# GpSimd's constants ahead of its first weight loads, and VectorE's identity copy behind the second statistics group

**Trace summary.** One profiled execution on the slowest core, in us unless ns is written; L12 is line 12 of the kernel. 1 busy time (PEld: TensorE's weight loads), 2 busy tenths in 40 slices (PEclk: granted clock), 3 DMA queues, 4 the chain that ended last, 5 costly groups with the idle time before them and its releaser, 6 DMA issues.

```text
span 2222.9 us, 67946 instructions; the slowest of 8 cores (2210.2 to 2222.9 us)
## 1 busy us (share of the span) xinstructions
PE 1946.0 (88%) x24214; PEld 1159.6 (52%) x24214; DVE 1402.9 (63%) x5022; ACT 2057.2 (93%) x2288; POOL 300.0 (13%) x337
## 2 busy tenths in 40 slices
PE   2879999999899998999899998997778788898886
PEld 2545664566556665566545554455544444454454
DVE  4647766777677776777667776773444467755542
ACT  3679999999999999999999999998999999998998
POOL 0030000000000000000122222221000000022322
PEclk9969999999999999999999999999999999999997
DMA  7491011100011011101500000012000011288985
GB/s 181 138 94 25 14 21 21 21 16 18 16 21 21 16 21 18 21 17 21 49 4 12 7 11 9 7 16 37 12 9 4 26 51 63 66 252 227 257 252 181
DMA packets 131239, 126.24 MB, mean 57 GB/s; under 512 B 90720, under 2 KB 107360, under 8 KB 130912
## 3 DMA queue, kind: packets, MB, share of 16 engines
q1 hardware_dynamic: 79840, 107.21, 16.8%
q0 software_dynamic: 51072, 14.68, 6.8%
HBM read 103.85 MB, written 32.70 MB: 61 GB/s over the span
## 4 chain that ended last, share of the span: by engine, by line
PE 60%; ACT 19%; issue 12%; DVE 5%; DMA 2%; ACTq 0%; DVEq 0%; SPq 0%; POOL 0%; POOLq 0%
PE RG L889 21%; ACT EB L1347 18%; PE PVB L940 11%; PE FB L973 7%; PE FB L1010 5%; PE FB L1020 4%; PE FB L980 4%; PE FB L1004 3%; PE FB L1006 3%; DVE EB L1164 2%; PE RG L868 1%; DMA WS<-g_sp 1%; PE RG L843 1%; DMA MB<-mT 1%; ACT XM L1323 1%
## 5 line engine op out<-in xcount | busy, mean ns | idle before, releaser
L1347 ACT ACTIVATE EB<-RG 128x1024 bf16<-128x1024 f32 (+2 forms) x2176 | 1975.0, 1035 | 95.4 <-PE RG L889 69.1
L1164 DVE SCALAR_TENSOR_TENSOR EB<-EB 128x256 bf16<-128x256 bf16 (+3 forms) x1904 | 735.9, 435 | 182.0 <-ACT EB L1347 180.2
L889 PE MATMUL RG<-QT,KTb 64*128 64x256 bf16 (+1 forms) x2688 | 240.0, 275 | 75.9 <-ACT EB L1347 67.2
L940 PEld LDWEIGHTS PVB<-VAb,EB 128*128 128x128 bf16 x5216 | 203.7, 98 | 126.9 <-issue 104.2
L889 PE MATMUL RG<-QT,KTa 64*128 64x256 bf16 (+1 forms) x2176 | 210.9, 274 | 61.4 <-ACT EB L1347 56.0
L706 POOL TENSOR_SCALAR_AFFINE_SELECT MT<-EB 128x512 bf16<-128x512 bf16 x128 | 102.2, 799 | 1163.1 <-ACT EB L1347 1106.4
L940 PE MATMUL PVB<-VAb,EB 128*128 128x65 bf16 (+1 forms) x5216 | 247.1, 188 | 12.7 <-issue 4.5
L973 PE MATMUL FB<-xnT,WS 128*128 128x512 bf16 x896 | 246.1, 385 | 4.1 <-DVE XM L1241 1.9
L940 PEld LDWEIGHTS PVB<-VAa,EB 128*128 128x128 bf16 x4224 | 178.2, 99 | 124.0 <-issue 101.7
L1004 PE MATMUL FB<-XM,EW 128*128 128x256 bf16 x1024 | 238.8, 272 | 0.0
L1006 PE MATMUL FB<-XM,EW 128*128 128x256 bf16 x1024 | 238.6, 272 | 0.0
(11 more groups left out here) (132 smaller groups left out, 1742.3 us busy)
## 6 DMA issues: line engine op xcount, KB each, us to landing
EW<-x SPq DMA_DIRECT2D x32, 512.0 KB, 6.6
XM<-wT SPq DMA_DIRECT2D x32, 512.0 KB, 6.2
MB<-mT SPq DMA_DIRECT2D x16, 512.0 KB, 4.2
g_sp<-EW SPq DMA_DIRECT2D x32, 256.0 KB, 4.4
s_sp<-S SPq DMA_DIRECT2D x112, 64.0 KB, 1.7
KTa<-x SPq DMA_DIRECT2D x16, 448.0 KB, 7.0
VAa<-s_sp SPq DMA_DIRECT2D x32, 224.0 KB, 7.3
WS<-g_sp SPq DMA_DIRECT2D x32, 224.0 KB, 7.4
```

Of the source, the lines that this page charges most:

```text
L889: mm = e.matmul(bank[:, h * 512 + c0:h * 512 + c0 + w], sta[64 * h:64 * h + 64, s0:s0 + 128], mov[64 * h:64 * h + 64, m0:m0 + w], start=Tr ...
L940: mm = e.matmul(s.PVB[:, o:o + w], sta, V[:, v0:v0 + w], start=(first and y == 0), stop=(end and y + 1 == len(todo)), skip_group_check=True)
L1164: op = e.scalar_tensor_tensor(a, a, 1.0, b, ALU.mult, ALU.add, accum_out=s.PART[:, col:col + 1])
L1347: e.activation(s.unit_cols(u, s.eb(u)), s.unit_cols(u, s.RG[u % 3][:, :]), AF.Exp, scale=(SC_FFN if x.kind == "F" else SC_MAIN)).then_inc( ...
```

**Old kernel.**

| | us |
|---|---|
| median of 3 runs | 2222.8 (2219.93 to 2231.31) |
| the profiled execution's own time | 2224.49 |
| its span, slowest core (core 1) | 2222.9 |
| spans of the 8 cores | 2210.2 to 2222.9 |
| ScalarE busy | 2057.2 (93%) |
| TensorE busy | 1946.0 (88%) |
| VectorE busy | 1402.9 (63%) |
| GpSimd busy | 300.0 (13%) |

**Task.**

```python
xn = _layernorm(x, axis=-1)
s = attn(xn, Wq, Wk, Wv)     # 16 heads of 64; softmax over all keys,
                             # then alpha set to 0 above the diagonal
g = _silu(ffn(xn, ...))      # route: logits = normed(xn) @ normed(sim) - sigmoid(gates)
                             # q,k,v: per-expert projections to 128, summed over the mask
                             # causal attention of width 128, per-expert output projection
x = x + s * g
```

**Change tried.** The three weight loads move from ahead of GpSimd's constants to behind the signal `g_init`. VectorE's wait for `g_init` and its copy to `idf` move from ahead of the first group of statistics to behind the second group, ahead of the wait for `p_n2`. No instruction is added or removed.

```diff
     def gpsimd_prog(self, e):
         s, d, sem = self, self.d, self.sem
-        self.load_w(e, "wk", 0, 1).then_inc(sem["dWk"], 16)
-        self.load_w(e, "wq", 0, 0).then_inc(sem["dWq"], 16)
-        self.load_w(e, "wv", 0, 2).then_inc(sem["dWv"], 16)
         e.memset(s.onb[:], 1.0)
         e.drain()
         e.affine_select(s.idb[:], s.onb[:], [[1, 128]], ALU.is_equal, 0.0, base=0, channel_multiplier=-1)
...
             e.memset(vv[:, :, 64:65], 1.0)
         e.drain().then_inc(sem["g_init"], 1)
+        self.load_w(e, "wk", 0, 1).then_inc(sem["dWk"], 16)
+        self.load_w(e, "wq", 0, 0).then_inc(sem["dWq"], 16)
+        self.load_w(e, "wv", 0, 2).then_inc(sem["dWv"], 16)
...
         e.drain().then_inc(sem["v_sq"], 1)
-        e.wait_ge(sem["g_init"], 1)
-        e.tensor_copy(s.idf[:], s.idb[:])
         mvp = s.mv[:].rearrange("p (i two) -> p two i", two=2)
...
             if g == 1:
+                e.wait_ge(sem["g_init"], 1)
+                e.tensor_copy(s.idf[:], s.idb[:])
                 e.wait_ge(sem["p_n2"], 1)
```

**Effect.** The kernel now needs 0.65% less time.

| | before | after |
|---|---|---|
| median, 15 runs each in turns | 2230.88 us | 2213.35 us |
| ratio, 95% interval | | 0.9935 [0.9913, 0.9958] |
| the ratio applied to the 2222.8 us known beforehand | 2222.8 us | 2208.4 us |
| span of the profiled execution, slowest core | 2222.9 us (core 1) | 2207.0 us (core 7) |
| spans of the 8 cores | 2210.2 to 2222.9 us | 2191.1 to 2207.0 us |

A forecast was written before the change was run, and what follows sets the result against it. The prologue waits for GpSimd's late constants, then transfers bind; what follows is bound by ScalarE (93% busy) and moves up whole. Minus 15.5 us, plus 0.5 to 1 us for shared transfers, gives 2208 us, range 2203 to 2218.

The forecast's parts named there:

- The reading of the gap: Prologue, GpSimd: some 21 us idle before the identity's select is its drain waiting until its own loads' descriptors are made.
- The term for the first group: Prologue: VectorE starts when the first tile lands; first group through at about 16 us instead of 31.5, 15.5 us earlier.
- The term for the rest of the prologue: Later prologue: transfers bind, some 58 us at 293 GB/s; last statistics at about 73 us instead of 88.83, 16 us earlier.
- The sum: Whole kernel: minus 15.5 us, plus 0.5 to 1 us for weights and inputs sharing the transfers; 2208 us.
- The weights: Prologue: issued about 1.5 us later, landing at 27 to 30 us, before the first projection at about 32 us.
- The copy of the identity: Prologue, VectorE: the copy behind group 1 costs 0.23 us, off no path.
- The strongest other side: GpSimd's first select pays the gap anywhere; weights land about 45 us, about 2224 us, no gain; within 0.5% given 0.21.

**Why the prediction was right, and where its reading was not.**

**The forecast.** It said 2208 us, 14.8 us less than 2222.8. Measured was a ratio of 0.9935 [0.9913, 0.9958], which makes 2208.4 us of 2222.8. The direction, the size and the place of the gain were right. That forecast and measurement lie within 1 us of each other is partly luck: the forecast took the whole gain from the prologue, where 12.2 us were found at the first scores, and the interval of the fall, 9.3 to 19.3 us, holds both 12.2 and 14.8.

**The main cause.** Before the change, VectorE's first statistics and TensorE's first transpose waited for constants which GpSimd made at 25.5 us (mean of the cores), because a drain of GpSimd stood behind its own three weight loads and held until they had landed. After it, the constants are made at 1.4 us, and VectorE starts at 8.2 us instead of 26.7. With the weight loads moved alone, and VectorE's copy left where it was, the kernel took 0.9919 [0.9891, 0.9948] of the time before, which is the whole gain. With the loads left ahead and only the drain behind them taken away, GpSimd's select came at 4.7 us, the main part began at 97.6 us instead of 108.6, and the time was 0.9954 [0.9928, 0.998].

**The reading of the gap.** The prediction took the 20.69 us of idle time ahead of GpSimd's select for the drain waiting "until the descriptors of its own loads are made". That it was the drain was right, and what it waits for was not. With x held back until the weights had landed, the same three loads made a gap of 7.92 us. Five kernels have a load ahead of the select. In the four that have a drain between the two, the select starts 0.2 to 0.3 us behind the landing of the last load ahead of it; in the fifth it does not wait:

| means of the 8 cores | last load ahead lands, us | select starts, us |
|---|---|---|
| before | 25.3 | 25.5 |
| only VectorE's copy moved | 28.9 | 29.2 |
| x held back until the weights are there | 12.0 | 12.2 |
| one load ahead of the constants | 13.5 | 13.7 |
| three loads ahead, no drain behind them | 32.4 | 4.7 |

The loads are slow because they share the transfers with the tiles of x. The third landed 21.5 us after its issue with x beside it and 8.7 us after its issue (on another core) without. The trace of before shows how they share. From 10 to 20 us (core 1) the two queues moved the same number of packets, but those of GpSimd hold some 250 bytes each and those of x some 3600 (q1 carries x, q0 GpSimd's loads; packets, MB, share of 16 engines):

```profile
q1 hardware_dynamic: 752, 2.74, 87.2%
q0 software_dynamic: 752, 0.19, 20.3%
```

From 22 to 24 us, with x almost through, GpSimd's queue moved more in 2 us than in those 10:

```profile
q0 software_dynamic: 1079, 0.27, 136.8%
q1 hardware_dynamic: 32, 0.09, 13.0%
```

That the descriptors were not what the gap waited for had been in the trace of before too: GpSimd's records of the loads end at 4.36 us, and a memset follows at once:

```profile
3.48 0.88 POOL L679 DMA_DIRECT2D WS<-wv  x1
4.34 0.23 POOL L687 MEMSET onb<- 128x128 bf16 x1
```

The Trainium skill, Perfetto Trace Analysis, in its section on DMA instructions of GpSimd, says that such a record ends when the last descriptor is written, and not when the data has moved. By that rule the descriptors were made at 4.36 us. The kernel without the drain agrees: its select starts at 4.67 us, where the record of its third load ends. The error cost the forecast nothing, since both readings put the constants at the start once the loads are behind them. It would have cost one that asked what happens to the gap when x loads more slowly, or when the drain goes.

**The term for the first group**, 15.5 us earlier. Right: the statistics of the first four tiles were through at 15.7 us instead of 31.6, and VectorE's first copy into `xnT` came at 23.5 us instead of 38.6, 15.1 us earlier.

**The term for the rest of the prologue.** The sum let all but 0.5 to 1 us of the 15.5 us through, for the sharing of the transfers. This is the mis-sized one: the last statistics came 12.2 us earlier, at 75.3 instead of 87.5 us in the mean, and the first score matmul 12.2 us earlier too, so that about 3 us went after the first copy into `xnT`. The last statistics were forecast 16 us earlier, at about 73 us.

Its reason held only up to 40 us. The prediction had the transfers bind the rest of the prologue, at 293 GB/s. Between the first and the last statistics VectorE waited 0.9 us for tiles of x before and 6.6 us after (mean of the cores), and of these 6.6 us only 1.0 us fell behind 40 us. From 40 to 70 us VectorE was busy for 97% of the time or more on the slowest core, and the transfers, at 235 to 271 GB/s, brought x about as fast as it was used. What stays when waits are taken off is VectorE's own work between these two marks: 59.1 us before and 59.8 us after. The sum comes out: the statistics start 18.5 us earlier, lose 5.6 us to tiles of x and 0.7 us to longer work, and end 12.2 us earlier. The forecast's 58 us of transfers and these 59 to 60 us of work lie close together, so that a limit which held for part of the stretch gave nearly the right end.

Two more runs fit this. With one load left ahead of the constants, the statistics started 6.7 us later than after the change, waited 5.0 us less for x, and the main part began only 0.9 us later, at 97.3 us. With x held back by 10 us the main part began 4.4 us later, at 100.8 us; VectorE's own work was 59.0 and 59.3 us in these two.

**The weights.** Forecast to land at 27 to 30 us, ahead of the first projection at 32. They landed at 32.9 us, and the projection started at 33.3 us. TensorE waited for them 0.7 us in the mean and at most 2.1 us, so the margin the prediction saw is not there. In the run with the loads moved alone one core lost 6.1 us to this wait, with the last load landing at 37.7 us.

**The copy of the identity.** Called off every path at 0.23 us, and that holds: the main part started at 97.9 us with the copy at the front and at 96.4 and 96.9 us in two profiles of the whole change, while the 8 cores of one profile differ by 4.5 us or more. Moved alone it is worth something, 0.9964 [0.9943, 0.9985], since VectorE can then work on two groups while `g_init` is still out; beside the moved loads it has nothing left to hide.

**The strongest other side**, that the first select pays the 21 us wherever it stands, is ruled out: it started at 1.4 us and took 0.29 us.

**What stays open.** The first scores came 12.2 us earlier, the whole time fell by 14.4 us with an interval of 9.3 to 19.3 us (the ratio's, of 2222.8), and the mean span of the 8 cores by 15.8 us in one profile of each. The prologue explains 12.2 us; whether there is a rest behind it can't be told from these runs.

**What to carry to other kernels.**

Put constants that other engines wait for ahead of an engine's own DMA issues, and look for every drain that stands behind such issues: it can hold until the data has landed, and beside other traffic that can be far longer than the load takes alone (21.5 against 8.7 us here). If the issues must come first, put the drains that the constants need ahead of them, and signal from the instructions themselves instead of from a drain behind them. When a wait at the front goes, price the gain at the next limit rather than by the length of the wait: here constants made 24 us earlier became 18.5 us of earlier start and 12.2 us of earlier finish, because VectorE's own 59 us of work and its first waits for x remained.

**What the runs showed of the hardware that was not expected.**

- A drain on GpSimd waited for GpSimd's own loads until 0.2 to 0.3 us behind their landing (means of the cores), in four kernels and at landings from 12.0 to 28.9 us. A select without a drain ran at once with three loads under way. The same shows later in the trace of before, where a mask select runs right behind a load that has not landed (the two loads of `kp` in that stretch took a median of 5.8 us to land):

```profile
144.95 0.88 POOL L737 DMA_DIRECT2D EW<-kp  x1
145.84 0.66 POOL L706 TENSOR_SCALAR_AFFINE_SELECT MT<-EB 128x512 bf16<-128x512 bf16 x1
```

- A GpSimd load of 256 KB in pieces under 512 B, issued beside tiles of x, fares much worse than those tiles: the last weight load took 26.7 us after the change, where tiles of x of 512 KB took a median of 8.5 us. Without x it took 8.7 us. The two queues moved packet for packet: 752 and 752 from 10 to 20 us before (core 1), and 556 and 554 from 10 to 18 us after (core 7), with 0.14 MB for GpSimd and 2.01 MB for x. The Trainium skill, DMA: Bandwidth & Descriptors, in its section on queues, rings and completion order, says that a transfer engine takes turns between queues packet by packet. The trace agrees in these equal counts; how many of the profile's packets make one turn is not shown.

- What such a load costs hangs on what stands beside it. With one load left ahead of the constants, the other two were issued at 14.5 and 15.5 us and landed 8.0 and 8.6 us later (core 0), as fast as without x: their packets moved almost all between 20 and 24 us, where x carried only 0.11 MB.
